# Two local-attention stacks: gelus, a table load and a step's exponential in another order

### What does this kernel compute?

```python
def attn_layer(x, Wqkv, qs, ksc, Wo):          # 16 heads of 64
    q, k, v = heads(x @ Wqkv)
    q, k = rotary(l2norm(q) * qs), rotary(l2norm(k) * ksc)
    # windows of 32 tokens; each sees its own and the one before
    sim = jnp.einsum('bhwie,bhwje->bhwij', bq, look(bk)) * 8.0
    attn = jax.nn.softmax(jnp.where(mask, -big, sim), -1)
    return jnp.einsum('bhwij,bhwje->bhwie', attn, look(bv)) @ Wo

def ffn_layer(x, g, bln, W1, b1, W2, b2):      # 2 x 341 hidden columns
    a, gate = jnp.split(layernorm(x, g, bln) @ W1 + b1, 2, -1)
    return a * jax.nn.gelu(gate, approximate=False) @ W2 + b2

for i in range(6):
    x = attn_layer(shift_tokens(x), ...) + x
    x = ffn_layer(shift_tokens(x), ...) + x
```

### Which lines change?

In step 0 of a round ScalarE does the first gelu, and with it the load of Gelu's table, ahead of the copy of the values (`v_rows`) and the second gelu behind it. The exponential of step 0's `attend` tile is left out there and done in step 1, behind the load of the exponentials' table and ahead of the keys' copy; in step 1 the third gelu comes ahead of the queries' copy. The sum and the reciprocal on VectorE go along into step 1, between `add_output` and the turning of the keys (rotary). GpSimd scales those probabilities behind the first `add_parts` of step 1, and TensorE turns them behind the two up products. Steps 2, 3 and 0 keep the order of these parts otherwise.

```diff
# GpSimd
             def step(t):
                 s, k, i, o, p, m = t.s, t.k, t.i, t.o, t.p, t.m
+                if t.front and k == 1:
+                    add_parts(i, 0)
                 if t.out:
                     wait(pool, inv_ready, o + 1)
                     pool.tensor_tensor(probs[:, p, :, :], probs[:, p, :, :],
...
+                if t.front and k != 1:
+                    add_parts(i, 0)
                 if t.front:
-                    add_parts(i, 0)
                     norm_qk(i, 0)
# VectorE
                 if t.add:
                     add_output(w, t.ws, (k + 1) % TPB)
+                if t.out and k == 1:
+
+                    sum_probs(o, p)
+                    inverse(o)
                 if t.front:
                     turn_pairs(s, k, 1)
...
-                if t.attend:
+                if t.attend and k != 0:
                     sum_probs(a, 1 - p)
...
-                if t.attend:
+                if t.attend and k != 0:
                     inverse(a)
# ScalarE
+            def exp(a, pa):
+                wait(act, diff_ready, a + 1)
+                act.activation(probs[:, pa, :, :], probs[:, pa, :, :], ACT.Exp).then_inc(exp_ready, 1)
+
...
+                if t.mlp and k == 1:
+                    gelu(m, 2)
                 if t.attend:
                     wait(act, qT_full, a + 1)
                     wait(act, s_full, a)
                     act.activation(qT[:, :, :].rearrange("p c t -> p (c t)"), ps_t[:, :], ACT.Copy).then_inc(qT_ready, 1)
                 if t.mlp and k == 1:
-                    gelu(m, 2)
                     act.preload_act_table_set("natural_log_exp_and_others")
+                if t.out and k == 1:
+                    exp(o, p)
                 if t.attend:
                     wait(act, kT_full, a + 1)
...
                 if t.front:
                     rnorm(i, 1)
+                if t.mlp and k == 0:
+                    gelu(m, 0)
                 if t.front:
                     wait(act, v_full, 2 * i + 2)
...
                     act.activation(v_rows[:, p, :, :].rearrange("p u x -> p (u x)"), ps_f[:, :],
                                    ACT.Copy).then_inc(v_ready, 1)
-                if t.attend:
-                    wait(act, diff_ready, a + 1)
-                    act.activation(probs[:, 1 - p, :, :], probs[:, 1 - p, :, :], ACT.Exp).then_inc(exp_ready, 1)
                 if t.mlp and k == 0:
-                    gelu(m, 0)
                     gelu(m, 1)
+                if t.attend and k != 0:
+                    exp(a, 1 - p)
# TensorE
-                if t.out:
+                if t.out and k != 1:
                     wait(pe, p_ready, o + 1)
                     wait(pe, kT_ready, a + 1 if t.attend else STEPS)
                     turn_probs(o, p)
...
                     up(m, 0)
                     wait(pe, x1_ready, w + 1 if t.add else STEPS)
                     up(m, 1)
+                if t.out and k == 1:
+                    wait(pe, p_ready, o + 1)
+                    wait(pe, kT_ready, a + 1 if t.attend else STEPS)
+                    turn_probs(o, p)
```

### What does the profiler show before the change?

One profiled execution on the slowest core, in us unless ns is written; L12 is line 12 of the kernel. 1 busy time (PEld: TensorE's weight loads), 2 busy tenths in 40 slices (PEclk: granted clock), 3 DMA queues, 4 the chain that ended last, 5 costly groups with the idle time before them and its releaser, 6 DMA issues. The chain is left out here.

```text
span 4276.0 us, 163724 instructions
## 1 busy us (share of the span) xinstructions
PE 4018.9 (94%) x70752; PEld 2743.3 (64%) x70752; DVE 2977.6 (70%) x4823; ACT 2687.0 (63%) x4781; POOL 2204.2 (52%) x1306
## 2 busy tenths in 40 slices
PE   7999799999999999999689999999999999977959
PEld 5777466666666666666456666666666666666746
DVE  5666677777777777777467777777777777555444
ACT  5666566667666666676367666676666666633343
POOL 1000566666666666666066666666666666421313
PEclk9999899999999999999799999999999999988979
DMA  1000244343444343443034343433443434200000
GB/s 60 22 21 20 82 115 114 98 115 103 104 108 114 100 112 99 112 109 83 23 102 114 101 111 98 113 105 102 108 114 101 111 101 111 66 6 3 1 4 11
DMA packets 234226, 352.20 MB, mean 82 GB/s; under 512 B 35776, under 2 KB 116272, under 8 KB 227376
## 3 DMA queue, kind: packets, MB, share of 16 engines
q1 hardware_dynamic: 233520, 341.82, 30.0%
HBM read 139.30 MB, written 1.05 MB: 33 GB/s over the span
## 5 line engine op out<-in xcount | busy, mean ns | idle before, releaser
L413 POOL TENSOR_TENSOR ffn_qk<-ffn_cos_part,ffn_sin_part 128x1024 f32<-128x1024 f32 x384 | 904.6, 2356 | 343.1 <-DVE ffn_sin_part L458 343.1
L419 POOL TENSOR_TENSOR ffn_qk<-ffn_qk,ffn_norms 128x1024 f32<-128x1024 f32 x384 | 731.2, 1904 | 315.2 <-ACT ffn_norms L569 307.1
L453 DVE TENSOR_TENSOR ffn_cos_part<-ffn_ps_f,all_table 128x1024 f32<-128x1024 f32 x384 | 470.1, 1224 | 525.5 <-ACT ffn_squares L558 525.5
L647 PE MATMUL ffn_ps_f<-ffn_w_qk,ffn_R 128*128 128x512 f32 x1536 | 749.4, 611 | 11.3 <-DVE ffn_sin_part L458 6.9
L426 POOL TENSOR_TENSOR ffn_probs<-ffn_probs,ffn_inv_sum 128x1024 f32<-128x1024 f32 x192 | 365.6, 1904 | 456.4 <-DVE ffn_inv_sum L495 456.4
L558 ACT ACTIVATE ffn_squares<-ffn_ps_f 128x512 f32<-128x512 f32 x768 | 451.5, 598 | 81.6 <-PE ffn_ps_f L647 80.9
L458 DVE TENSOR_TENSOR ffn_sin_part<-ffn_ps_f,all_table 128x512 f32<-128x512 f32 x768 | 490.8, 680 | 0.0
L695 PEld LDWEIGHTS ffn_ps_t<-ffn_probsT,ffn_values 64*64 64x64 f32 x24576 | 376.6, 135 | 146.1 <-issue 106.5
L465 DVE TENSOR_REDUCE ffn_sum_sq<-ffn_squares 128x16 f32<-128x1024 f32 x384 | 463.9, 1208 | 0.0
L657 PEld LDWEIGHTS ffn_ps_t<-all_ident,ffn_qk 128*128 128x128 f32 x3072 | 350.6, 141 | 144.9 <-issue 141.7
L657 PE MATMUL ffn_ps_t<-all_ident,ffn_qk 128*128 128x128 f32 x3072 | 399.7, 273 | 29.4 <-ACT ffn_oT L583 24.6
(11 more groups left out here) (356 smaller groups left out, 6560.6 us busy)
## 6 DMA issues: line engine op xcount, KB each, us to landing
ffn_values<-ffn_v_rows SPq DMA_DIRECT2D x1248, 128.0 KB, 2.4
ffn_w_qk<-in_Wqkv SPq DMA_DIRECT2D x48, 1024.0 KB, 5.2
ffn_values<-ffn_v_rows SPq DMA_DIRECT2D x576, 64.0 KB, 2.0
ffn_w_v<-in_Wqkv SPq DMA_DIRECT2D x48, 512.0 KB, 5.9
ffn_w_o<-in_Wo SPq DMA_DIRECT2D x48, 512.0 KB, 4.9
ffn_w<-in_W SPq DMA_DIRECT2D x48, 341.0 KB
attn_a_w_pair<-in_a_qkv SPq DMA_DIRECT2D x32, 192.0 KB, 2.3
ffn_w<-in_W SPq DMA_DIRECT2D x48, 128.0 KB
```

What stands on the lines that cost most here:

```text
L413: pool.tensor_tensor(qk[:, g, :], cos_part[:, :], sin_part[:, :], ALU.add).then_inc(summed, 1)
L419: pool.tensor_tensor(view, view, norms[:, g, :].unsqueeze(2).to_broadcast([P, HEADS, DH]), ALU.mult).then_inc(qk_ready, 1)
L453: dve.tensor_tensor(cos_part[:, :].rearrange("p (h e) -> p h e", e=DH), ps_f[:, :].rearrange("p (h e) -> p h e", e=DH), cos, ALU.mult)
L647: pe.matmul(ps_f[:, 512 * (c % 2):512 * (c % 2) + 512], R[:, s % B, P * k:P * k + P], w_qk[:, s % 2, 512 * c:512 * c + 512], start=True, s ...
```

### How long did it take before?

| | |
|---|---|
| time, median of 3 runs | 4280.3 us (4279.01 to 4282.46) |
| time of the profiled execution | 4277.73 us |
| its span | 4276.0 us |
| mean granted TensorE clock | 0.972 |
| TensorE (PE) busy | 4018.9 us, 94% |
| TensorE weight loads (PEld) busy | 2743.3 us, 64% |
| VectorE (DVE) busy | 2977.6 us, 70% |
| ScalarE (ACT) busy | 2687.0 us, 63% |
| GpSimd (POOL) busy | 2204.2 us, 52% |
| SPq, values<-v_rows, 128 KB | x1248, 2.4 us to landing |

### Did it help?

Faster: a run takes 0.63% less time than it did.

The changed kernel takes 4251.71 us (median of 4 runs, 4250.56 to 4257.98) beside 4281.37 us for the kernel before on the same chip (4 runs, 4279.01 to 4282.46): a ratio of 0.9937, with a 95% interval of 0.9925 to 0.9949. The profiled executions have spans of 4276.0 and 4248.8 us, and the mean granted clock is 0.972 in both. Busy times are nearly the same (ScalarE 2687.0 us both times, VectorE 2977.6 and 2977.8); what shrank is waiting.

A forecast was written before the change was run, and what follows sets the result against it. It took TensorE and ScalarE to hold each other by turns in the local-attention stacks; of 2.4 us only 0.35 us per round reach the next step, 48 x 0.35 = 17 us, giving 4264 us, range 4245 to 4281.

The forecast's parts named there:

- TensorE waited for ScalarE at the beginning of step 1: Local-attention stacks: TensorE, done with the first step, waits for ScalarE's copy of oT; its turning of the queries waits 0.49 us.
- the turning 0.9 us earlier: TensorE's turning of the queries follows the third gate's product directly, some 0.9 us earlier.
- The copy of oT starts 2.4 us earlier.: ScalarE's copy of oT starts as soon as its bank is full, at about 1049.0, 2.4 us earlier.
- The values' copy comes 0.3 us later, and nothing waits for it.: ScalarE, end of the first step: table load and one gelu go ahead; the values' copy comes 0.3 us later, nothing waiting.
- The exponential ahead of the keys' copy holds the scores, which gain only 0.4 us, and 0.35 us reach the next step.: ScalarE, second step: the exponential takes 1.05 us without idle time; keys' copy and scores gain 0.4 us, 0.35 us passes on.
- The copy of probsT comes later and passes the loss on through the norms and the values' copy.: Behind the up products probsT's copy comes about a microsecond later, using up 1.38 us idle; about 0.35 us is passed on.
- 48 rounds: Both local-attention stacks: the change acts once per round in 48 rounds, each gaining 0.35 us, 17 us in all.
- ScalarE's row of step 1 becomes the longer one: Strongest opposite way: ScalarE's second-step row and the next oT copy end 0.3 us later, 14 us more, 4295 us.

### Why was the prediction right, and where it was off?

It forecast 4264 us (4245 to 4281) and 4251.71 was measured. The main cause is the one that it named: TensorE waited for ScalarE at the beginning of step 1. The trace sizes it. Before, TensorE's third gate product waited 0.31 us for the first gelu, and the turning of the queries 0.73 us for the copy of oT, whose bank it reuses; with the change both waits are gone, and 0.09 us of a new one stands ahead of the scores. The prediction had put the turning 0.9 us earlier; it came 1.04 us earlier in the step. Step 1 falls from 17.28 to 16.35 us (medians) in the 44 full rounds, those in which a tile enters attention and a gelu is done, and no other step of a full round changes by as much as 0.05 us in the mean.

- *The copy of oT starts 2.4 us earlier.* Right: 2.16 us within the step (0.39 instead of 2.55 us after the first project product starts). Most of that is worth nothing, since TensorE has 1.8 us of project products and 0.9 us of gate products to do before it wants the bank of oT. With the exponential put off but the table load and the first gelu left behind the values' copy, the copy of oT came 1.2 us later than with the whole change, yet step 1 took 16.64 us and the kernel 4262.61. So 0.64 of the 0.93 us per round are there without the table load's move; how the exponential and the third gelu's new place share them no run shows.
- *The values' copy comes 0.3 us later, and nothing waits for it.* Right in effect: in the median round it is 0.27 us later. But TensorE's next project products do wait for that copy; they start on time because it still ends 0.06 to 0.6 us ahead of them.
- *The exponential ahead of the keys' copy holds the scores, which gain only 0.4 us, and 0.35 us reach the next step.* This is the term that was mis-sized: 0.93 us per round got through. The keys' copy itself gained 0.68 us in the step (7.05 instead of 7.73 us after the first project product starts). And before the change the scores had hung on TensorE's own project products, 1.81 us long: the keys' copy had ended 0.34 us ahead of the scores (859.90 against 860.24). Its 0.68 us of gain and these 0.34 us let the scores come 0.98 us earlier. With the exponential cut to one key in 64 the keys' copy came 0.64 us earlier still, and step 1 went only from 16.35 to 16.26 us.
- *The copy of probsT comes later and passes the loss on through the norms and the values' copy.* It does come 0.78 us later in the step (12.74 instead of 11.96 us after its start), but the values' copy behind it had 1.08 us of idle time ahead of it, waiting for the projection of the values; that idle time is used up, and the values' copy still starts 0.93 us earlier in the step. Nothing is passed on.
- *48 rounds.* Only 44 are full. What the count left out altogether is the drained round at the end of a stack, behind the last tile. There the put-off exponential, its sum, scaling and turning stand in a chain that nothing covers, and each stack ends 5.3 us later; the opening rounds give up about 0.6 us more in each stack. The sum of all 44 steps, 38.4 us less, minus 2 x 5.3 and 2 x 0.6 makes 26.6 us, beside 27.2 us between the profiled spans and 29.7 us between the medians. With the order of before kept in the first two rounds and the drained one, the kernel took 4237.08 us.
- *ScalarE's row of step 1 becomes the longer one* (the way to 4295 us). It did not: ScalarE had idle time left, and the idle time in front of the copy of probsT grew from 1.38 to 2.92 us. What would have taken the gain back is the place of the turning: with the probabilities turned ahead of the up products again, step 1 took 17.18 us and the kernel 4284.38 in one run.

So the prediction had the wait and its cause right, but its number came near by luck, through two errors against each other: it gave the full rounds 21 to 24 us too little (17 instead of 38.4, or 40.9 by medians), and it did not count about 12 us that the ends of the stacks cost.

### What carries over to other kernels?

Ask for each moved operation which engine wants its result next and when that engine is free to take it: an earlier copy is worth the wait that it ends, not the time by which it moves, and a later one costs nothing as long as the taker has work of its own. When work is put off into the next step of a pipeline, put its user behind work that is ready, and keep the old order where the pipeline fills and drains, since nothing covers the chain there. Read TensorE's waits from differences of starts over a whole step; here the idle time in one row showed 0.49 of 1.04 us.

### What did the runs show of the hardware?

The drained round also cost clock. Busy time by stretches of the changed kernel there (us, PE, PEld, DVE, ACT and POOL busy with instructions, granted clock, DMA share, GB/s):

```profile
2018.00:2021.00 3.00, 0.28 (x3) 0.28 (x4) 2.06 (x4) 0.00 (x0) 1.90 (x1) 1.00 0.00 0
2021.00:2023.00 2.00, 0.89 (x12) 0.65 (x13) 0.00 (x0) 1.02 (x1) 0.00 (x0) 0.80 0.00 0
2023.00:2026.60 3.60, 3.60 (x129) 3.54 (x130) 0.00 (x0) 0.00 (x0) 0.00 (x0) 0.50 0.02 5
```

After 3.08 us of idle time, 1.09 us of turning and 1.11 us of idle time the granted clock is at 0.50, the 1.2 GHz level, and the weighing of the values takes 3.64 us; in the kernel that keeps the old order at the ends the clock stays at 1.00 and the same 128 matmuls take 2.07. So of the 6.60 us by which the last gap between copies of oT grew (7.79 to 14.39), 1.57 are slow matmuls, and the rest is mostly waiting.

A switch of ScalarE's table costs a load of 1.28 us here and little beside it: in step 1 of the changed kernel the queries' copy ends at 856.02, the load runs from 856.04 to 857.32, and the exponential starts at 857.34. From the start of that copy to that of the exponential it takes 2.34 us, where the copy of oT, as long and with no load behind it, is followed after 0.90 us (851.64 to 852.54); the switch thus costs 1.44 us in all.

```profile
855.00 1.02 ACT L604 ACTIVATE ffn_qT<-ffn_ps_t 128x1024 f32<-128x1024 f32 x1 [0.19 <-PE ffn_ps_t L671]
...
856.04 1.28 ACT L606 ACT_TABLE_LOAD   x1
...
857.34 1.06 ACT L587 ACTIVATE ffn_probs<-ffn_probs 128x1024 f32<-128x1024 f32 x1
```

The Trainium skill, page "ScalarE: Activation LUTs", section "What ACT_TABLE_LOAD costs", gives about 1283 ns for the load and a drain of about 1380 ns more for every switch. The trace agrees with the load and shows no such drain: 0.01 to 0.03 us lie on either side of it, in both switches of all 44 full rounds.
